# A weight ring of six places and three kept blocks in place of four and five, with the chain's places taken from a table

### What is the reference?

```
xn = layernorm(x)                                   # over the last axis
# attention: 32 query heads, 8 key/value heads, head size 32, causal, with rope
q, k, v = xn @ wq.T, xn @ wk.T, xn @ wv.T
s = softmax(rope(q) @ rope(k).T / sqrt(32) + mask) @ v @ wo.T
# the thought chain: one row per batch element
t = layer_norm(xn)[:, -1, :] @ agg_w + agg_b
for _ in range(4):
    h = gelu(layer_norm(t) @ d1_w + d1_b)           # d1_w 1024 x 4096
    t = t + h @ d2_w + d2_b                         # d2_w 4096 x 1024
b = t @ bc_w + bc_b
g = silu(layer_norm(xn + sigmoid(xn @ gate_w + gate_b) * b))
out = x + s * g
```

### Which lines change?

RING goes from 4 to 6 and KEEP from 5 to 3: the same memory, but two more landed blocks ahead and two blocks of each step (31 and 32 of the blocks, counted from agg) that are loaded again each time instead of once. Over the kernel 124 ring loads and 3 kept ones stand in place of 116 and 5. place_chain() with its costs is gone; PLACES, a table of 164 numbers, gives for each group the half slot (counted over HALF_SLOTS) at which it stands.

```diff
-PARTS, RING, KEEP = KT // 2, 4, 5
+PARTS, RING, KEEP = KT // 2, 6, 3
...
-SLOT_US = {"x": 3.2, "k": 3.0, "q": 2.9, "v": 2.5, "g": 2.7, "s": 0.92, "tail": 0.3, "o": 2.6, "o7": 1.3}
...
 HALVED = ("k", "q", "v", "g", "s", "o")
+HALF_SLOTS = [(s, half) for s, slot in enumerate(SLOTS[:CHAIN_SLOTS]) for half in range(2) if half or slot[0] in HALVED]
+PLACES = [
+    0, 1, 1, 4, 4, 4, 6, 8, 8, 8, 8, 8, 8, 8, 12, 15, 15, 23, 23, 24, 31, 33, 33, 37,
+    37, 37, 45, 45, 45, 45, 46, 48, 52, 52, 52, 56, 56, 58, 60, 63, 63, 74, 74, 74, 74, 74, 74, 74,
...
+]
 
 
 def place_chain():
     chain = [([], []) for _ in SLOTS]
-    now, last, last_burst, taken, landed = START_US, 0.0, -1.0, [], {}
-    todo = list(GROUPS)
...
+    for group, place in zip(GROUPS, PLACES, strict=True):
+        s, half = HALF_SLOTS[place]
+        chain[s][half].extend(group)
+    return chain
+
+
+CHAIN = place_chain()
```

More of the change, by code:

```diff
@@ L167 @@
 LOADS = [b for b in range(NB) if b in RING_NO or b < FIRST_KEPT + KEEP]
-SLOT_US = {"x": 3.2, "k": 3.0, "q": 2.9, "v": 2.5, "g": 2.7, "s": 0.92, "tail": 0.3, "o": 2.6, "o7": 1.3}
-START_US, BURST_US, TILED_US, LOAD_US, AFTER_US, LOAD_DELAY_US, SLACK_US, FIRST_LOAD_US = (
-    8.0, 0.9, 0.35, 3.05, {"mean": 1.3, "var": 1.0, "norm": 1.3, "sel": 2.4, "burst": 1.2, "next": 0.0, "gelu": 4.0, "bc": 2.5}, 2.0, 1.0, 22.0)
-OTHER_LOADS = {"x": 0.5, "k": 0.25, "q": 0.25, "v": 0.25, "g": 0.15, "s": 0.15, "tail": 0.1, "o": 0.1, "o7": 0.1}
@@ L174 @@
-FIRST_BC = SLOTS.index(("o", 0, 3))
-HALVED = ("k", "q", "v", "g", "s", "o")
+HALVED = ("k", "q", "v", "g", "s", "o")
+HALF_SLOTS = [(s, half) for s, slot in enumerate(SLOTS[:CHAIN_SLOTS]) for half in range(2) if half or slot[0] in HALVED]
+PLACES = [
[7 rows of a table added]
+]
 def place_chain():
     chain = [([], []) for _ in SLOTS]
-    now, last, last_burst, taken, landed = START_US, 0.0, -1.0, [], {}
-    todo = list(GROUPS)
[L183 to L237, removed]
@@ L240 @@
-CHAIN, END_US = place_chain()
+    for group, place in zip(GROUPS, PLACES, strict=True):
[3 more added lines that the diff above has]
+CHAIN = place_chain()
 XS_AT = {SLOTS.index(("s", KV - 1, 8)): XS_ORDER[0], SLOTS.index(("s", KV - 1, 12)): XS_ORDER[1],
```

### What did one profiled run look like?

The page is one execution under the profiler, slowest core; times in us unless marked ns, Lnnn a source line. Parts: engine busy times, 40 slices in busy tenths (PEclk is TensorE's granted clock), DMA queues, the critical chain, the costliest instruction groups (busy, mean ns, idle before and its releaser), DMA issues.

```text
span 660.8 us, 8946 instructions; the slowest of 8 cores (640.9 to 660.8 us)
## 1 busy us (share of the span) xinstructions
PE 535.0 (81%) x3501; PEld 294.6 (45%) x3501; DVE 308.0 (47%) x594; ACT 187.4 (28%) x305; POOL 221.5 (34%) x150
## 2 busy tenths in 40 slices
PE   3589977967659999959998989996979884897960
PEld 2556443635447776713343333332323321266960
DVE  5753332322101434315467747557465604328997
ACT  4441110311102100022334445431324632343310
POOL 3502210110000000013637393835265563813354
PEclk9999989899959999978989998995969898889995
DMA  8988999999999899999739999991999779835103
GB/s 238 303 285 286 297 326 308 293 320 316 303 274 282 226 315 326 309 280 318 264 86 299 285 343 295 317 313 71 266 314 304 271 239 314 316 92 219 64 1 127
DMA packets 30025, 171.91 MB, mean 260 GB/s; under 512 B 4128, under 2 KB 5024, under 8 KB 11808
## 3 DMA queue, kind: packets, MB, share of 16 engines
q1 hardware_dynamic: 29728, 171.28, 82.9%
q10 hardware_dynamic: 256, 0.07, 0.0%
HBM read 162.87 MB, written 8.39 MB: 259 GB/s over the span
## 4 chain that ended last, share of the span: by engine, by line
PE 42%; DMA 33%; DVE 12%; issue 5%; POOL 3%; ACT 2%; SPq 1%; DVEq 0%; POOLq 0%; ACTq 0%
DMA ring<-in_chain_w 21%; PE cp L1183 14%; PE pb L1083 12%; PE pa L1097 5%; DMA kept<-in_chain_w 5%; PE pb L1141 4%; PE pb L1108 3%; DMA raw<-in_main_w 3%; DMA k_scratch<-r 3%; DMA kept<-in_x 2%; DVE junk L925 1%; DVE mxa L932 1%; ACT hl L748 1%; POOL rstd L639 1%; DVE hl_o L895 1%
## 5 line engine op out<-in xcount | busy, mean ns | idle before, releaser
L819 ACT ACTIVATE pr<-pb 128x512 f32<-128x512 f32 (+1 forms) x160 | 86.2, 555 | 150.8 <-PE pb L1141 80.9
L628 POOL TENSOR_TENSOR acc<-acc,pr 128x1536 f32<-128x1536 f32 (+5 forms) x48 | 102.2, 2130 | 24.8 <-ACT pr L819 20.8
L925 DVE CUSTOM_DVE_ANT_0 junk<-pa,mask_q 128x256 bf16<-128x256 f32 (+1 forms) x128 | 66.6, 555 | 66.9 <-PE pa L1097 59.0
L1183 PE MATMUL cp<-ring,t_pad 128*4 128x512 f32 (+1 forms) x576 | 78.2, 636 | 18.3 <-DMA ring<-in_chain_w 15.4
L1083 PEld LDWEIGHTS pb<-hl,xt 128*128 128x128 f32 x576 | 73.1, 196 | 23.9 <-issue 20.1
L1097 PE MATMUL pa<-ks,qs 96*128 96x512 f32 (+1 forms) x192 | 73.9, 438 | 12.1 <-DVE mxa L925 6.3
L1083 PE MATMUL pb<-xt,hl 128*128 128x512 f32 x288 | 78.6, 421 | 3.1 <-DVE xt L889 3.1
L1083 PE MATMUL pb<-hl,xt 128*128 128x256 f32 x576 | 78.8, 292 | 2.7 <-DVE rt L911 1.7
L1141 PE MATMUL pb<-qs,ks 97*128 97x512 f32 (+1 forms) x160 | 69.7, 447 | 3.6 <-issue 3.6
L1083 PEld LDWEIGHTS pb<-xt,hl 128*128 128x128 f32 x288 | 55.1, 200 | 32.6 <-issue 21.9
L895 DVE TENSOR_TENSOR hl<-raw,hl 128x2048 fp32r<-128x2048 f32 x9 | 22.7, 2526 | 93.9 <-ACT hl L748 93.8
(11 more groups left out here) (118 smaller groups left out, 488.5 us busy)
## 6 DMA issues: line engine op xcount, KB each, us to landing
ring<-in_chain_w SPq DMA_DIRECT2D x116, 1024.0 KB, 12.5
raw<-in_main_w SPq DMA_DIRECT2D x10, 1024.0 KB, 11.5
qs<-q_scratch SPq DMA_DIRECT2D x24, 256.0 KB, 12.1
kept<-in_chain_w SPq DMA_DIRECT2D x5, 1024.0 KB, 27.1
kept<-in_x SPq DMA_DIRECT2D x8, 512.0 KB, 7.2
q_scratch<-r SPq DMA_DIRECT2D x8, 512.0 KB, 15.7
raw_o<-in_main_w SPq DMA_DIRECT2D x4, 1024.0 KB, 10.4
k_scratch<-r SPq DMA_DIRECT2D x4, 512.0 KB, 11.5
```

The lines of the kernel that those rows point to most:

```text
L628: nc.gpsimd.tensor_tensor(acc[:, :, SUB * j:OWN], acc[:, :, SUB * j:OWN], piece(j), ALU.add).then_inc(add_done, 1)
L819: nc.scalar.activation(piece(j)[:, :, c0:c0 + w], st[n % len(st)][:, 0:REP * w] .rearrange("p (h t) -> p h t", h=REP), ACT.Exp, scale=SCAL ...
L925: last = nc.vector.tensor_tensor_reduce(out=junk[:, k % 2, n * w:(n + 1) * w], in0=at_, in1=mask_q[:, 512 - w:512], scale=1.0, scalar=3 * ...
L1183: last = nc.tensor.matmul(cp[r:r + rows, :], lhs(kh * PARTS + part), place[:, kh, nb * 512:(nb + 1) * 512], start=start, stop=stop)
```

### How long did it take before?

| | us |
|---|---|
| median of 2 runs | 670.62 (666.03 and 675.21) |
| the profiled execution, its own time | 662.55 |
| its span, on the slowest core (7) | 660.8 |
| the spans of the 8 cores | 640.9 to 660.8 |

### What was predicted before the run?

The prediction took the load stream as the bound from 40 to 216 us, PE until 586, then a DVE, POOL and PE chain. Terms -9 - 1 - 7 - 2 = -19 us gave 643.5 on the profile's scale; it said 647, range 637 to 664.

### What happened to the run time?

Faster: a run takes 3.4% less time than it did.

The changed kernel takes 643.77 us (median of 11 runs, 639.46 to 650.54) where the kernel before took 667.33 beside it (10 runs, 662.61 to 675.21): a ratio of 0.9657, 95% interval 0.9619 to 0.9696, so 23 us or 3.4% faster. Two later comparisons of the same kernel gave 0.957 [0.9514, 0.9626] and 0.9607 [0.9556, 0.9658]. Medians here are of all executions, but in some of them one die is slower at a lower granted clock, and the ratios leave these out (in experiment 6 that leaves one execution, 630.86 us, and two of the change beside it, 635.65 and 636.88). Forecast were 647 us and a range of 637 to 664.

A forecast was written before the change was run, and what follows sets the result against it.

The forecast's parts named there:

- the 42 us: From 216 to 586 us: stream time without transfer in three stretches, 10.8 + 22.5 + 8.6 us.
- A: Up to slot g(0,1): PE's exposed waits go, gain limited by qs landing; -9 us, ends -4 and -17.
- the slack alone: Lower end of the part up to g(0,1): only the 4.0 us between qs landing and its use is gained.
- 3.3 + 2 from qs landing sooner: Up to g(0,1): one block fewer ahead of qs gives 3.3 us, early fill of two more places 2.
- B: 216 to 540 us: fewer ring waits and places, against chain latency and late operands; -1 us, ends -12 and +12.
- 6 + 3 us of chain latency and late operands: 216 to 540 us: added 6 us for two more exposed chain steps, 3 us for the second head's qs and ks.
- ring waits under 3 us: Sign for 216 to 540 us: PE's ring waits there would be under 3 us.
- C: 540 to 586 us: two more ring places remove 7 of 10.3 us of ring waits; -7 us, ends 0 and -12.
- D: The end: four bursts behind the column sums, -9.3; later broadcast and first gate pass, net +6.8; -2 us, ends -9 and +5.
- Rival 1: Stream becomes the bound, the added loads not hidden in idle time; 651.5 us, up to 657; chance 24%.
- Rival 2: Each head's ks and qs land later behind six ring loads, not four; 667 us, or 681 without slack; chance 12%.
- Rival 3: 450 to 585 us: removing waits raises PE's granted clock, up to 16 us more gain, 627 us; chance 6%.

The follow-up runs named there:

- experiment 6: The change with SP's rope-result stores and head 0's key and query loads issued ahead of each slot's ring loads; 640.54 us, against 641.57 for the change beside it.
- experiment 8: The change with bursts 30 to 35 and what follows them spread over slots v4 to g(0,2), not all at g(0,1); 638.33 us, ratio 0.9588.
- experiment 11: The change with the bc group back at slot o(0,3) and SP's stores, key and query loads ahead of the ring loads; 634.53 us, ratio 0.9568.
- experiment 2: The table alone: the change with RING 4 and KEEP 5; 663.62 us, ratio 1.0018 to the kernel before.
- experiment 7: The change with the six reloads of blocks 31 and 32 cut to an eighth of their bytes (results not the reference's); 628.51 us, ratio 0.945.
- experiment 4: The change with sel 8 and bursts 132 to 135 back ahead of the last head's column sums; 643.25 us, ratio 0.9714 to the kernel before.
- experiment 3: The change with only the bc group put back from slot o(1,2) to o(0,3); 634.19 us, ratio 0.9517 to the kernel before.
- experiment 10: The change with the bc group back at slot o(0,3), repeated beside the change on one chip; 632.84 us, ratio 0.9547 to the kernel before.
- experiment 1: The ring alone: the kernel before with RING 6 and KEEP 3, its planner making its own order; 683.08 us, ratio 1.0289.

### Why was the prediction right or wrong, point by point?

- **What bounds it.** Held up in the main. In the first part experiments 6, 8 and 11 move waits about, and experiments 8 and 11 show that no gain comes out. In the rest four places make PE wait while the stream idles (experiment 2), as the 42 us were read.
- **A, -9 us.** In the profiled execution the first row-max product came 4.2 us sooner (221.4, not 215 to 218), with the forecast wait for qs ahead of it (3.8 us); that is the lower end, the slack alone. The waits for blocks were 14.4 us, not under 12. SP issued qs at 202.9 to 203.9 us, 5 to 6 us sooner than in the earlier trace rows, but the last part took 17.4 us to land, not 11.7, with three ring blocks asked for at 174.0, 183.5 and 186.5 us still coming in ahead of it (205.6, 210.5 and 215.7). The step that failed is "3.3 + 2 from qs landing sooner" as a fixed sum. The other executions in the table have 6.5, 8.7 and 13.3 us, so -9 is inside what executions of this work scatter over, though against a trace of the kernel before from another comparison. And A does not last: at s(0,0) 1.6 us are left (3.3, 4.4 and 10.7 in the others), because the row load of head 0 is waited for 6.4 us there. The prediction left that wait out; before, the same place held 3.6 us of idle time.
- **B, -1 us.** Mis-sized; measured -5.5 in the profiled execution and -13.9, -12.8 and -5.0 in the others, by the table. The rows below are s(0,0) to s(7,0) of the kernel before, of the change and of its third comparison, each on its slowest core.

```profile
286.70:535.80 249.10, 222.12 (x1420) 83.27 (x1420) 140.08 (x333) 93.54 (x175) 130.53 (x68) 0.90 0.84 264
```

```profile
285.20:528.80 243.60, 218.02 (x1419) 83.32 (x1419) 134.17 (x333) 92.78 (x175) 130.47 (x68) 0.90 0.91 294
```

```profile
283.40:518.60 235.20, 215.72 (x1420) 83.50 (x1420) 134.24 (x333) 92.50 (x175) 130.21 (x67) 0.91 0.93 304
```

  PE's busy time on this core fell by 4.1 and 6.4 us, near the 5 forecast for the fewer places, at the same clock. Over the eight cores it fell by 11.8 and 14.3 us in the median, and the clock rose from 0.90 to 0.94 and 0.95: the sum has no term for that. 222.3 us of work at 0.94 in place of 0.90 would be 9.5 us less, an estimate. Its idle time on this core fell by 1.4 and 7.5 us (27.0 before, 25.6 and 19.5). A second step that failed is the 6 + 3 us of chain latency and late operands: none of it is in the waits. They went down instead, the wait for the norm's sum (2.8 us) is gone, and that for the row-max results fell from 7.1 + 6.3 + 1.9 to 5.6 + 2.1 + 1.9 us. A third is "ring waits under 3 us", the six blocks taken as free: 18.0 us in the profiled execution, none longer than 3.1, and 8.3 in the third, against 16.8 before and 3.3 with the blocks lightened (experiment 7).
- **C, -7 us.** Right in kind. On the slowest core s(7,0) to the end of the sums is 16.4 us shorter, 7.0 of which are the four bursts (experiment 4); 9.4 are left. Over the eight cores it is 13.0 us shorter, 9.4 of which are the bursts; 3.6 are left. The forecast lies between. No wait for the ring after 520 us is longer than 2.7 us. The clock changed here too: the median over the cores is 0.85 in this stretch before and 0.98 now.
- **D, -2 us.** Both halves were of the right kind and a little large: the bursts gave 7.0 and not 9.3, and the end gives 5.4 back and not 6.8 (68.8 us from the sums to DVE's end before, 74.2 now). The sums at 565.3 and the pass 29.7 us behind them lie in what was forecast, 558 to 568 and 29 to 32. Of the bursts it isn't the waits that shrank (2.90 us before, 3.04 in experiment 4) but the matmuls, from 6.4 to 4.0 us, with a granted clock of 0.84 before and 1.00 there between s(7,0) and the sums; over the eight cores the bursts gave 9.4. The bc group's place is 1.7 of the 5.4 (experiments 3 and 10).
- **Rival 1 (the stream becomes the bound).** Not in the sum, though its sign, over 15 us of ring waits after 216 us, appeared. The sign was badly chosen: it counts waits, and what went elsewhere weighed more. Half of the rival may be right all the same: the added loads probably cost something (experiment 7).
- **Rival 2 (operands stuck in the queue).** Wrong for the change, right for the deeper ring without the table (experiment 1, +2.9%). Right was also what was said against it: it is the placing that keeps the ring's requests away from ks and qs. The Trainium skill (DMA: Bandwidth & Descriptors, Queues, rings and completion order) has each DMA engine's ring of a queue consumed in order. The trace agrees in direction: 17.3 to 19.3 us behind five blocks, 13.7 to 15.8 behind four.
- **Rival 3 (the clock).** Its time, 627, did not come, and on the slowest core the mean granted clock over the heads is 0.90 before and 0.90 and 0.91 now: 0.82 became 0.92 from 450 to 540 us, but 0.96 became 0.85 from 370 to 450 us. The rise itself was there, on that core from s(7,0) to the sums (0.84 before, 0.95 now), and on the others in the whole of the heads: seven of eight have 0.92 to 0.95 in the profiled execution, where all eight had 0.88 to 0.91 before. With the table alone it stays 0.90, with the ring alone it is 0.87. What raised it isn't separated: PE's idle time in the heads is nearly the same (23.4 before, 22.6 now, in the median).
- **The sum.** -18 in the profiled execution (657.5 to 639.5) against -19, and -23, -29 and -26 by the ratios of the three comparisons. That the total came so near was partly luck, as its parts missed both ways: on the slowest core A left 1.6 us at s(0,0) in place of 9, B gave 5.5 in place of 1, C 9.4 in place of 7, and D 1.6 in place of 2.

### What carries over to other kernels?

Where PE waits and the stream idles in the same stretch, the depth of the ring and the order of the requests are one change: tried apart, the one cost 2.9%, the other gave nothing, and together they gave 3.4%. In a stretch where the stream is full, moving work or loads only moves the wait; ask what is late next before filling an idle gap. Before a term is read from one trace, look how far two executions of the same code lie apart at that point, here up to 9 us, and read it on all eight cores: here the slowest core hid both the clock's part and more than half of the gain in the heads.

### What did the runs show of the hardware?

- A full stream did not run at one rate: 315 GB/s in the kernel before and 292 and 299 in two executions of the change, from 120 to 189 us at a share of 0.99 and 1.00. Over the eight cores that is 305 to 315, 283 to 297 and 295 to 321 GB/s; what made the difference isn't shown. The forecast took 315 as given.
- The load of 8 KB on ScalarE's queue took 5.9 us from issue to landing beside the loads of SP's queue, though nothing stood in its own queue; that is the 6.4 us wait. The Trainium skill (DMA: Bandwidth & Descriptors, Queues, rings and completion order) says that a transfer's semaphore lands only after every earlier write of that DMA engine, across its queues. That would give such a delay; no run here separates it from other causes.
- The same subtraction on DVE (hl_o, 128x2048) takes 2.28 us and 4.53 us. In the change it starts at 590.54 beside a product on POOL of the gate and the broadcast row, and loses 2.25 us ahead of the first gate pass; with bc back POOL's product falls elsewhere, and both such instructions take 2.28 (experiment 3):

```profile
590.53 2.39 POOL L604 TENSOR_TENSOR gate<-gate,bcast 128x1024 f32<-128x1024 f32 x1 [13.53 <-DVEq L950]
```

  The Trainium skill (GPSIMD Engine Reference, Specifications) has POOL's access to SBUF shared with DVE, with contention where the DVE instruction has two inputs there. The trace agrees: the time lost is about the length of POOL's instruction. The other cores show it by degrees: in the same execution a core with no overlap took 2.29 us, one with 0.65 us of overlap 2.80, one with 1.17 us 3.33, and those with the whole 2.39 us 4.53. So DVE got next to nothing done while POOL's instruction ran.
